# Last routing steps, three payload buffers and a second product by row halves in a gated cross-attention and mixture-of-experts kernel

## The chip, the cores and the metric

One program runs on one core of a Trainium2 chip. The metric is the device time of an execution in microseconds (us). The engines are TensorE (PE; its weight loads stand apart as PEld), VectorE (DVE), ScalarE (ACT), GpSimd (POOL) and SyncE (SP), which issues most DMAs. Each engine runs its own instructions in order and waits on semaphores for the others.

## What is computed

There are 8 batches of 256 rows of width 256, and a context of 120 rows for each.

```
x = x + tanh(g_xattn) * attention(layernorm(x), ctx, ctx, mask)     # 16 heads; logits = tanh(q.k * scale / 4) * exp(log_C)
z = layernorm(x)
gate_logits = z @ W_gate                                            # 8 experts
top_w, top_idx = top_k(gate_logits, 2);  top_w = softmax(top_w)
for e in range(8):
    h = gelu(z @ W_in[e] + b_in[e])                                 # 256 -> 1024
    out += combine[..., e] * (h @ W_out[e] + b_out[e])              # 1024 -> 256
x = x + tanh(g_ffn) * out
```

## The kernel before

**First half.** A software pipeline of steps handles batch b's scores and values in step b, the projection, residual and second norm of batch b-1, and the routing of batch b-2. In each step ACT computes tanh and exp of the scores (L490, L500, two halves each), copies the turned queries (L475), the attention values (L483) and the turned second norm (`xn2_turned`, L507). DVE adds the residual (L638), takes its statistics, and `norm2` (L648) writes the normalized rows into a payload buffer `pay[b % 2]`. PE turns them (`turn_xn2`, L971) and ACT copies the result. PE multiplies with the gate (L1068), DVE picks the two experts (`choose`, L658 to L676), and PE counts by two small matmuls (`rank`, L1079 and L1080) which place of its expert each row gets. DVE's `slots` (L683 to L707) makes the row numbers. POOL computes the reciprocal root of the variance (`rstd`, L348 and L350), the exponential of the gap of the two logits (`choice`, L354) and the weights in the payload (L361 to L365), and `send` issues four indirect DMAs for each batch (L370), which scatter the payload rows into `slot_rows`, a DRAM tensor with a region for each expert. `norm2(b)` may write its buffer only after the four DMAs of batch b-2 have landed (`sent`).

**Second half.** Rows come back in tiles of 256 (two row halves of 128, called s), 19 of them here. For a tile, PE turns `xs` (L971), DVE splits the turned rows into a high and a low part (`turned`, L846 and L848), PE does the first product (L1130, 48 matmuls), ACT applies the gelu twice for each of four pairs of 128 columns (L558: high part `hid_parts`, full `hid`), DVE subtracts to get the low part (`low`, L869), PE does the second product with the high parts (L1144, 32 matmuls) and then the low parts (L1152, 16 matmuls), DVE evicts a row half each (L885), and POOL adds the rows into the output by an indirect DMA (L442). While a tile runs, DVE also splits half of the next expert's weights (L748 to L763).

**Turn-over.** The first two tiles, of experts 0 and 1, start before the routing of the last two batches (6 and 7) is done: those steps stand among the matmuls of tile 0. The order of everything is written out by hand. Banks of PSUM are shared: `rank` of batch 6 wrote bank 6 and of batch 7 bank 7, the same banks as the two row halves of the second product:

```
            pe.wait_ge(xn2_t_done, B)
            turn_slots(1)
            pe.wait_ge(rank_read, B)
            second_product_high(0, 0)
```

DVE counts `rank_read` up in `slots` (L697). On POOL the last two steps are `choice(6)`, `rstd(7)`, `send(6)`, then `choice(7)`, `send(7)`.

## Time and profile before

| what | value |
|---|---|
| median of 3 runs | 354.15 us (352.54 to 356.06) |
| the profiled execution | 353.65 us, span 351.7 us |
| PE busy | 322.6 us (92%) |
| DVE busy | 260.0 us (74%) |
| ACT busy | 195.3 us (56%) |
| POOL busy | 135.0 us (38%) |
| mean granted TensorE clock | 0.978 |

The profile is of one execution; its own time is 1.95 us above its span. The first half runs to about 105 us, the turn-over to 121 us, and from there on tile follows tile; the last matmul ends near 342 us.

### The profile page before, as it was taken

The numbers are of one execution on the slowest core, as the hardware profiler recorded it, in microseconds if no ns is written. First come the engines' busy times: TensorE is split into PE (matmuls) and PEld (weight loads), VectorE is DVE, ScalarE is ACT, GpSimd is POOL, SyncE is SP. The second block draws the span as 40 slices with busy tenths as digits, with TensorE's granted clock in tenths as the row PEclk, the third lists the DMA queues.
The fourth block names the chain that finished last, engine by engine and source line by source line (L and its number), as shares of the span: only waits on it lengthen the run. The fifth ranks groups of instructions, "written<-read, shape, count | busy, mean of one in ns | idle before, by whom it ended". The sixth has DMA issues, their size and how long they took to land.

```text
span 351.7 us, 9511 instructions
## 1 busy us (share of the span) xinstructions
PE 322.6 (92%) x3364; PEld 300.7 (85%) x3364; DVE 260.0 (74%) x706; ACT 195.3 (56%) x369; POOL 135.0 (38%) x181
## 2 busy tenths in 40 slices
PE   7599987998898699999999999999999999999980
PEld 7467776676667699999999999999999999999980
DVE  2766887986797595558987798898789887975560
ACT  1698887778776524652564356336633663366330
POOL 2433376756565643331243123312331343033302
PEclk9699999999999989999999999999999999999997
DMA  6999742255137424375285294482339233223212
GB/s 177 321 275 306 251 144 101 78 177 203 62 107 238 169 93 91 62 223 141 30 245 131 69 273 62 120 241 30 62 94 265 30 60 76 43 34 60 48 15 30
DMA packets 35309, 46.03 MB, mean 131 GB/s; under 512 B 3151, under 2 KB 31055, under 8 KB 35151
## 3 DMA queue, kind: packets, MB, share of 16 engines
q1 hardware_dynamic: 24456, 30.57, 28.9%
q0 software_dynamic: 7088, 9.51, 15.5%
q10 hardware_dynamic: 3735, 5.55, 5.1%
q8 instruction: 20, 0.33, 0.4%
q14 instruction: 10, 0.08, 0.1%
HBM read 29.49 MB, written 16.13 MB: 130 GB/s over the span
## 4 chain that ended last, share of the span: by engine, by line
PE 60%; DVE 13%; issue 7%; ACT 7%; POOL 6%; DMA 5%; DVEq 2%; POOLq 0%
PE bank L1130 25%; PE bank L1144 18%; PE bank L1152 9%; DMA slot_rows<-pay,slot_i 4%; ACT probs L500 3%; PE bank L971 3%; POOL slot_rows L370 3%; DVE hid_parts L869 2%; ACT probs L490 2%; POOL rstd L350 2%; DMA x_all<-x 1%; DVE bn L586 1%; PE bank L1014 1%; PE bank L1046 1%; PE bank L996 1%
## 5 line engine op out<-in xcount | busy, mean ns | idle before, releaser
L558 ACT ACTIVATE hid_parts<-bank,b_in_now 128x256 fp32r<-128x256 f32 x152 | 66.2, 506 | 113.1 <-PE bank L1130 113.0
L442 POOL DMA_INDIRECT out<-y_sb,dest_i x38 | 63.5, 1670 | 154.1 <-DVE y_sb L885 148.3
L1130 PE MATMUL bank<-xs_t,w_in_sb 128*128 128x256 f32 x912 | 112.0, 281 | 0.0
L1130 PEld LDWEIGHTS bank<-xs_t,w_in_sb 128*128 128x128 f32 x912 | 109.4, 188 | 0.0
L1144 PE MATMUL bank<-w_out_sb,hid_parts 128*128 128x256 f32 x608 | 78.1, 287 | 2.9 <-DVE base L697 2.9
L1144 PEld LDWEIGHTS bank<-w_out_sb,hid_parts 128*128 128x128 f32 x608 | 74.8, 192 | 3.2 <-DVE base L697 3.2
L869 DVE TENSOR_TENSOR hid_parts<-hid,hid_parts 128x512 fp32r<-128x512 f32 x76 | 51.8, 687 | 24.5 <-ACT hid L558 24.5
L558 ACT ACTIVATE hid<-bank,b_in_now 128x256 f32<-128x256 f32 x152 | 66.8, 518 | 0.0
L1152 PE MATMUL bank<-w_out_sb,hid_parts 128*128 128x256 f32 x304 | 39.8, 282 | 0.3 <-DVE hid_parts L869 0.2
L370 POOL DMA_INDIRECT slot_rows<-pay,slot_i x32 | 34.1, 1067 | 10.6 <-issue 7.0
L1152 PEld LDWEIGHTS bank<-w_out_sb,hid_parts 128*128 128x128 f32 x304 | 37.5, 188 | 0.8 <-DVE hid_parts L869 0.7
L490 ACT ACTIVATE probs<-bank,scal 120x2048 f32<-120x2048 f32 x16 | 31.5, 1966 | 12.0 <-PE bank L996 12.0
L500 ACT ACTIVATE probs<-probs,key_bias,scal 120x2048 f32<-120x2048 f32 x16 | 33.6, 2100 | 0.6 <-DVE key_bias L781 0.6
L885 DVE SCALAR_TENSOR_TENSOR y_sb<-bank,wgt,b_wgt 128x256 f32<-128x256 f32 x38 | 16.9, 480 | 3.8 <-PE bank L1152 3.1
L996 PE MATMUL bank<-q_t,keys 32*120 32x256 f32 x384 | 16.3, 301 | 3.6 <-ACT probs L490 2.1
L1046 PE MATMUL bank<-wo_sb,att_t 128*128 128x256 f32 x64 | 15.8, 389 | 4.0 <-DVE top_i L662 2.7
L753 DVE TENSOR_TENSOR w_in_sb<-w_in_raw,w_in_sb x14 | 17.2, 1226 | 2.2 <-DVE hid_parts L869 1.7
L348 POOL TENSOR_SCALAR ve<-mv 128x2 f32<-128x2 f32 x16 | 3.9, 246 | 38.5 <-DVE mv L590 38.5
L996 PEld LDWEIGHTS bank<-q_t,keys 32*120 32x120 f32 x384 | 12.9, 185 | 6.5 <-issue 3.9
L1014 PE MATMUL bank<-probs,ones_pad 120*32 120x128 f32 x512 | 18.2, 285 | 0.2 <-ACT probs L500 0.2
L1046 PEld LDWEIGHTS bank<-wo_sb,att_t 128*128 128x128 f32 x64 | 11.5, 189 | 6.8 <-issue 2.8
L1023 PE MATMUL bank<-probs,vals 120*32 120x256 f32 x256 | 17.2, 388 | 0.0
(127 smaller groups left out, 366.0 us busy)
## 6 DMA issues: line engine op xcount, KB each, us to landing
w_in_raw<-w_in SPq DMA_DIRECT2D x6, 1024.0 KB, 5.7
w_out_raw<-w_out SPq DMA_DIRECT2D x6, 1024.0 KB, 9.7
xs<-slot_rows SPq DMA_DIRECT2D x20, 260.0 KB, 2.7
slot_rows<-pad SPq DMA_DIRECT2D x17, 260.0 KB, 5.6
w_in_raw<-w_in ACTq DMA_DIRECT2D x2, 1024.0 KB, 7.3
out<-x_all SPq DMA_DIRECT2D x8, 256.0 KB
w_out_raw<-w_out ACTq DMA_DIRECT2D x2, 1024.0 KB, 9.4
keys_raw<-keys_dram SPq DMA_DIRECT2D x8, 240.0 KB, 10.3
```

The costliest lines, as they stand in the source:

```text
L370: pool.indirect_dma_start(out=slots_dram, out_offset=bass.IndirectOffsetOnAxis(ap=slot_i[b % 2][:, k, s:s + 1], axis=0), in_=pay[b % 2][:, ...
L442: pool.indirect_dma_start(out=out, out_offset=bass.IndirectOffsetOnAxis(ap=dest_i[:, s:s + 1], axis=0), in_=y_sb[:, s, :], in_offset=None, ...
L490: act.activation(probs[:, b % 2, c * CH:(c + 1) * CH, :], SC[0:NK, :, :].rearrange("k r (h q) -> k (r h) q", q=S), ACT.Tanh, scale=scal2[0 ...
L500: act.activation(both, both, ACT.Exp, bias=key_bias[:, b:b + 1], scale=scal2[0:NK, 1:2]).then_inc(exp_done, 1)
L558: ins = act.activation(out[:, 2 * m + k, :], HB[m][:, k * SLOT:(k + 1) * SLOT], ACT.Gelu, bias=b_in_now[i][:, 2 * m + k:2 * m + k + 1])
L869: dve.tensor_tensor(hid_parts[:, 1, 2 * m:2 * m + 2, :], hid[:, 2 * m:2 * m + 2, :], hid_parts[:, 0, 2 * m:2 * m + 2, :], ALU.subtract).th ...
L996: ins = pe.matmul(SC[0:NK, r, p * S:(p + 1) * S], k[rows, k_part, c * PH + p, :], q[rows, q_part, c, :], start=((k_part, q_part) == PARTS[ ...
L1014: ins = pe.matmul(SV[r * ROWS:(r + 1) * ROWS, :], ones_pad[:, v, :], probs[:, b % 2, h, s * P:(s + 1) * P], start=(v == 0), stop=(v == SUM ...
L1046: ins = pe.matmul(AT[:, s * D:(s + 1) * D], att_t[:, c, s * P:(s + 1) * P], wo_sb[:, c, :], start=(c == 0), stop=(c == DC - 1))
L1130: ins = pe.matmul(HB[m // 2][:, (m % 2) * SLOT:(m % 2 + 1) * SLOT], w_in_sb[i][:, w_part, c, m * P:(m + 1) * P], xs_t[:, x_part, c, :], st ...
L1144: pe.matmul(YB[s][:, 0:D], hid_parts[:, 0, m, s * P:(s + 1) * P], w_out_sb[i][:, w_part, m, :], start=(m == 0 and w_part == 0), stop=False)
L1152: ins = pe.matmul(YB[s][:, 0:D], hid_parts[:, 1, m, s * P:(s + 1) * P], w_out_sb[i][:, 0, m, :], start=False, stop=(m == FC - 1))
```

## The change

- There are three payload and row-number buffers (`PAYS = 3`) with three `sent` semaphores, so `norm2(b)` waits for the scatters of batch b-3.
- `rank` of batch 6 writes bank 6 and of batch 7 bank 5 (`AT`), which the second product doesn't use. PE waits for `rank_read` of 7 batches, no longer 8, ahead of tile 0's second product.
- On POOL `rstd(7)` comes ahead of `choice(6)`, and `choice(7)` stands between the second and the third scatter of batch 6.
- In the first half's steps `scores(b + 1, 0)` goes ahead of `rank(b - 2)` on PE.
- DVE: the three instructions for `key_bias` move ahead of `norm1(0)`; `attend(7)` goes between the two halves of `turned(0)`; `low` of pairs 1, 2 and 3 of tile 0 goes ahead of, between and behind `slots(7)` and `turned(1)`; in the loop all `low` parts go ahead of `turned(t + 1)`.
- PE: the second product goes by row halves: all 16 high matmuls of half 0, 8 of half 1, the 8 low ones of half 0, the other 8 high ones of half 1, its 8 low ones. In tile 1 the turning of the next rows stands behind the first 24. Half 0 waits for the previous tile's eviction of half 0 alone.

```diff
@@ buffers and banks
+    PAYS = 3
-        pay = pair_of(lambda i: sb(f"pay{i}", [P, ST, PAY]))
+        pay = [sb(f"pay{i}", [P, ST, PAY]) for i in range(PAYS)]
         def rank_bank(b):
-            return AT if b < LATE else bank[:, 6 + b - LATE, :]
+            return AV if b == LATE else AT
+        def sent_by(i, b):
+            return 16 * TOPK * ST * ((b + PAYS - 1 - i) // PAYS)
@@ POOL
+                        if choose_next and k == 0 and s == ST - 1:
+                            choice(b + 1)
-            for b in range(3, B + 2):
+            for b in range(3, B):
                 step(b)
+            rstd(B - 1, mv2, ve2, mv2_done, ve2_done, rstd2, rstd2_done)
+            choice(B - 2)
+            send(B - 2, choose_next=True)
+            send(B - 1)
@@ DVE
             def norm2(b):
-                if b >= 2:
-                    dve.wait_ge(sent[b % 2], (b // 2) * (16 * TOPK * ST))
+                if b >= PAYS:
+                    dve.wait_ge(sent[b % PAYS], sent_by(b % PAYS, b))
             last = B - 1
-            turned(0)
-            attend(last)
+            turned(0, between=last)
...
             choose(last)
+            low(1, 0)
             slots(last)
+            low(2, 0)
             turned(1)
+            low(3, 0)
             keep_tail(1)
-            for m in range(1, HP):
-                low(m, 0)
@@ DVE, the loop over tiles
-                    low(1, t)
+                    for m in range(1, HP):
+                        low(m, t)
                     turned(t + 1)
-                    low(2, t)
                     if more:
                         low_w_out(1 - i, half, t)
-                    low(3, t)
@@ PE
+                if b + 1 < B:
+                    scores(b + 1, 0)
                 if 0 <= b - 2:
                     rank(b - 2)
-                if b + 1 < B:
-                    scores(b + 1, 0)
+            def high_rows(i, t, s, ms):
+                if ms[0] == 0:
+                    pe.wait_ge(y_sb_done, t * SS + s if later(t, 1) else 1)
+                for m in ms:
+                    if m % 2 == 0 and s == 0:
+                        pe.wait_ge(gelu_high, t * HP + (m // 2 + 1))
+                    for w_part in range(2):
+                        pe.matmul(YB[s][:, 0:D], hid_parts[:, 0, m, s * P:(s + 1) * P],
+                                  w_out_sb[i][:, w_part, m, :], start=(m == 0 and w_part == 0), stop=False)
+            def low_rows(i, t, s):
+                for m in range(FC):
+                    if m % 2 == 0 and s == 0:
+                        pe.wait_ge(hid_low, t * HP + (m // 2 + 1))
+                    ins = pe.matmul(YB[s][:, 0:D], hid_parts[:, 1, m, s * P:(s + 1) * P],
+                                    w_out_sb[i][:, 0, m, :], start=False, stop=(m == FC - 1))
+                ins.then_inc(y_done, 1)
+            def second_product(i, t, turn_next=None):
+                high_rows(i, t, 0, range(FC))
+                high_rows(i, t, 1, range(HP))
+                if turn_next is not None:
+                    turn_slots(turn_next)
+                low_rows(i, t, 0)
+                high_rows(i, t, 1, range(HP, FC))
+                low_rows(i, t, 1)
-            pe.wait_ge(rank_read, B)
-            second_product_high(0, 0)
-            second_product_low(0, 0)
+            pe.wait_ge(rank_read, LATE + 1)
+            second_product(0, 0)
```

POOL at the turn-over, from the end of batch 5's scatters to those of batch 7. Here ve2, rstd2 are of batch 7, pay0 of batch 6 and pay1 of batch 7. Before:

```order
L370 DMA slot_rows<-pay1,slot_i1 20480x260 x4
L354 TENSOR_TENSOR egap<-euler,gap 128x2
L348 TENSOR_SCALAR ve2<-mv2 128x2
L350 TENSOR_TENSOR rstd2<-ve2,minus_half 128x2
L361 TENSOR_SCALAR pay0<-den,scal2 128x2
L362 COPY pay0<-idx 128x2
L363 COPY pay0<-tok_id 128x2
L365 TENSOR_TENSOR pay0<-pay0,egap 128x2
L370 DMA slot_rows<-pay0,slot_i0 20480x260 x4
L354 TENSOR_TENSOR egap<-euler,gap 128x2
L361 TENSOR_SCALAR pay1<-den,scal2 128x2
```

After:

```order
L375 DMA slot_rows<-pay2,slot_i2 20480x260 x4
L353 TENSOR_SCALAR ve2<-mv2 128x2
L355 TENSOR_TENSOR rstd2<-ve2,minus_half 128x2
L359 TENSOR_TENSOR egap<-euler,gap 128x2
L366 TENSOR_SCALAR pay0<-den,scal2 128x2
L367 COPY pay0<-idx 128x2
L368 COPY pay0<-tok_id 128x2
L370 TENSOR_TENSOR pay0<-pay0,egap 128x2
L375 DMA slot_rows<-pay0,slot_i0 20480x260 x2
L359 TENSOR_TENSOR egap<-euler,gap 128x2
L375 DMA slot_rows<-pay0,slot_i0 20480x260 x2
L366 TENSOR_SCALAR pay1<-den,scal2 128x2
```

The reciprocal root of batch 7 has moved ahead of batch 6's `egap`, and batch 7's `egap` ahead of two of batch 6's four scatters.

DVE from the member flags of batch 7 on (the rows from den to slot_i1 are its `slots`, hid_parts are the low parts of tile 0, xs_t is the turning of tile 1). Before:

```order
L676 TENSOR_TENSOR member<-onehot 128x16
L683 TENSOR_SCALAR den<-egap 128x2
...
L707 CAST slot_i1<-slot_f 128x4
L846 CAST xs_t<-bank 128x512
L848 TENSOR_TENSOR xs_t<-bank,xs_t 128x512
L853 COPY tail<-xs 128x8
L869 TENSOR_TENSOR hid_parts<-hid,hid_parts 128x512 x3
L891 TENSOR_TENSOR w_in_sb1<-w_in_raw1,w_in_sb1 128x1024
L830 TENSOR_TENSOR filled<-base,first_row 128x8
```

After:

```order
L687 TENSOR_TENSOR member<-onehot 128x16
L881 TENSOR_TENSOR hid_parts<-hid,hid_parts 128x512
L694 TENSOR_SCALAR den<-egap 128x2
...
L718 CAST slot_i1<-slot_f 128x4
L881 TENSOR_TENSOR hid_parts<-hid,hid_parts 128x512
L856 CAST xs_t<-bank 128x512
L860 TENSOR_TENSOR xs_t<-bank,xs_t 128x512
L881 TENSOR_TENSOR hid_parts<-hid,hid_parts 128x512
L865 COPY tail<-xs 128x8
L903 TENSOR_TENSOR w_in_sb1<-w_in_raw1,w_in_sb1 128x1024
L840 TENSOR_TENSOR filled<-base,first_row 128x8
```

One low part stands ahead of `slots`, one behind it, and the last behind the turning.

PE, tile 1 (expert 1), from its first product to the end of its second. Before:

```order
L1130 MATMUL bank<-xs_t,w_in_sb 128x256 x48
L1144 MATMUL bank<-w_out_sb,hid_parts 128x256 x32
L971 MATMUL bank<-ident,xs 128x128 x4
L1152 MATMUL bank<-w_out_sb,hid_parts 128x256 x16
L1196 TENSOR_LOAD plan
```

After:

```order
L1141 MATMUL bank<-xs_t,w_in_sb 128x256 x48
L1155 MATMUL bank<-w_out_sb,hid_parts 128x256 x24
L982 MATMUL bank<-ident,xs 128x128 x4
L1162 MATMUL bank<-w_out_sb,hid_parts 128x256 x8
L1155 MATMUL bank<-w_out_sb,hid_parts 128x256 x8
L1162 MATMUL bank<-w_out_sb,hid_parts 128x256 x8
L1212 TENSOR_LOAD plan
```

The first low matmul has moved 8 matmuls forward, and so has the turning of tile 2's rows.

## Rows read from the trace of the kernel before

**Rows 1.** The page's chain that ended last, by line (share of the span).

```profile
PE bank L1130 25%; PE bank L1144 18%; PE bank L1152 9%; DMA slot_rows<-pay,slot_i 4%; ACT probs L500 3%; PE bank L971 3%; POOL slot_rows L370 3%; DVE hid_parts L869 2%; ACT probs L490 2%; POOL rstd L350 2%; DMA x_all<-x 1%; DVE bn L586 1%; PE bank L1014 1%; PE bank L1046 1%; PE bank L996 1%
```

**Rows 2.** Timeline (start, us, instruction, [idle before <- releaser]): POOL, DVE, `norm2` of batches 2 and 4.

```profile
53.34 0.71 POOL L350 TENSOR_TENSOR rstd<-ve,minus_half 128x2 f32<-128x2 f32 x1
55.55 0.78 DVE L648 TENSOR_SCALAR pay<-x_all,mv,rstd 128x256 f32<-128x256 f32 x2 [1.55 <-DMA slot_rows<-pay,slot_i]
...
78.16 0.71 POOL L350 TENSOR_TENSOR rstd<-ve,minus_half 128x2 f32<-128x2 f32 x1
79.78 0.73 DVE L648 TENSOR_SCALAR pay<-x_all,mv,rstd 128x256 f32<-128x256 f32 x2 [0.97 <-DMA slot_rows<-pay,slot_i]
```

**Rows 3.** Timeline: PE and ACT behind those norms.

```profile
57.08 0.60 ACT L507 ACTIVATE xn_t<-bank 128x512 f32<-128x512 f32 x1 [1.88 <-PE bank L971]
...
80.58 0.66 PE L971 MATMUL bank<-ident,pay 128*128 128x128 f32 x4 [0.76 <-DVE pay L648]
81.27 0.60 ACT L507 ACTIVATE xn_t<-bank 128x512 f32<-128x512 f32 x1 [1.25 <-PE bank L971]
```

**Rows 4.** Waits of PE for the residual ahead of a rank (us in total, times, longest).

```profile
PE bank L1079 <- DVE x_all L638: 2.0, 4, 0.6
```

**Rows 5.** Timeline: first exp on ACT, and PE at that time.

```profile
14.18 2.10 ACT L500 ACTIVATE probs<-probs,key_bias,scal 120x2048 f32<-120x2048 f32 x1 [0.60 <-DVE key_bias L781]
...
15.20 1.11 PE L971 MATMUL bank<-ident,xn 128*128 128x128 f32 x4
```

**Rows 6.** Timeline: PE at the turn-over.

```profile
105.78 1.99 PE L1046 MATMUL bank<-wo_sb,att_t 128*128 128x256 f32 x8 [0.92 <-DVE att_t L632]
...
112.96 0.66 PE L971 MATMUL bank<-ident,pay 128*128 128x128 f32 x4 [1.07 <-DVE pay L648]
...
117.64 0.60 PE L971 MATMUL bank<-ident,xs 128*128 128x128 f32 x4
121.17 5.60 PE L1144 MATMUL bank<-w_out_sb,hid_parts 128*128 128x256 f32 x32 [2.94 <-DVE base L697]
```

**Rows 7.** Timeline: POOL at the turn-over.

```profile
110.33 0.72 POOL L354 TENSOR_TENSOR egap<-euler,gap 128x2 f32<-128x2 f32 x1 [1.29 <-DVE gap L666]
111.36 0.71 POOL L350 TENSOR_TENSOR rstd<-ve,minus_half 128x2 f32<-128x2 f32 x1
114.80 1.09 POOL L370 DMA_INDIRECT slot_rows<-pay,slot_i  x1 [0.73 <-POOL pay L365]
...
119.70 0.75 POOL L354 TENSOR_TENSOR egap<-euler,gap 128x2 f32<-128x2 f32 x1
```

**Rows 8.** Windows: busy us of PE, PEld, DVE, ACT, POOL, granted clock, DMA share, GB/s.

```profile
118.30:121.10 2.80, 0.00 (x0) 0.00 (x0) 0.58 (x6) 1.10 (x4) 1.90 (x4) 1.00 0.29 103
122.00:123.00 1.00, 1.00 (x6) 1.00 (x6) 0.96 (x4) 0.00 (x0) 0.54 (x1) 0.50 0.00 0
```

**Rows 9.** Timeline: a steady tile (ACT's last high gelu, PE's second product).

```profile
146.20 0.90 ACT L558 ACTIVATE hid_parts<-bank,b_in_now 128x256 fp32r<-128x256 f32 x2
...
146.35 4.04 PE L1144 MATMUL bank<-w_out_sb,hid_parts 128*128 128x256 f32 x32
150.23 2.07 PE L1152 MATMUL bank<-w_out_sb,hid_parts 128*128 128x256 f32 x16
```

**Rows 10.** Timeline: a POOL instruction beside a DVE one.

```profile
62.57 1.81 POOL L354 TENSOR_TENSOR egap<-euler,gap 128x2 f32<-128x2 f32 x1
...
63.12 1.22 DVE L723 CAST w_out_sb<-w_out_raw 128x2048 fp32r<-128x2048 f32 x1
```

**Rows 11.** Timeline: three starts of a first product in the loop, and DVE's last low part.

```profile
199.74 5.77 PE L1130 MATMUL bank<-xs_t,w_in_sb 128*128 128x256 f32 x48
...
209.86 0.68 DVE L869 TENSOR_TENSOR hid_parts<-hid,hid_parts 128x512 fp32r<-128x512 f32 x1
...
211.88 5.78 PE L1130 MATMUL bank<-xs_t,w_in_sb 128*128 128x256 f32 x48
...
223.62 5.92 PE L1130 MATMUL bank<-xs_t,w_in_sb 128*128 128x256 f32 x48
```

More of the change, by code:

```diff
@@ L275, in _ @@
                 base_rows(b)
-            for i in range(2):
-                sp.wait_ge(sent[i], 16 * TOPK * ST * ((CLOSED + 1 - i) // 2))
+            for i in range(PAYS):
+                sp.wait_ge(sent[i], sent_by(i, CLOSED))
             sp.wait_ge(klo_done, B // 2)
@@ L289, in _ @@
             end_with_pad(sp, 0, pad_out)
-            for i in range(2):
-                sp.wait_ge(sent[i], 16 * TOPK * NT // 2)
+            for i in range(PAYS):
+                sp.wait_ge(sent[i], sent_by(i, B))
             def load_slots(e):
@@ L782, in _ @@
                               ).then_inc(shift_done, 1)
+            norm1(0)
+            split_keys(0)
+            low_query(0)
+            dve.wait_ge(x_in[1], 16)
+            stats1(1)
+            norm1(1)
             dve.memset(tail[:, :, :], 0.0).then_inc(xs_free, 1)
@@ L840, in make_plan, with turned @@
                 dve.tensor_copy(plan[0:1, 3 * E:4 * E], n_tiles[0:1, :]).then_inc(plan_done, 1)
-            def turned(t):
+            def turned(t, between=None):
                 dve.wait_ge(tx_done, t + 1)
@@ L846, in turned @@
                 dve.tensor_copy(xs_t[:, 0, :, :], turned_x).then_inc(xs_high, 1)
+                if between is not None:
+                    attend(between)
                 dve.wait_ge(xs_high, t + 1)
@@ L1054, in turn_xn2 @@
                     pe.wait_ge(xn2_t_done, b)
-                turn(TQ, pay[b % 2]).then_inc(t2_done, 1)
+                turn(TQ, pay[b % PAYS]).then_inc(t2_done, 1)
             def gate(b):
@@ L1060, in gate @@
                     pe.wait_ge(av_kept, B)
-                if b < LATE:
+                else:
                     pe.wait_ge(x2_done, b + 1)
-                    if b >= 1:
+                    if 1 <= b < LATE:
                         pe.wait_ge(rank_read, b)
@@ L1135, in first_product @@
                         ins.then_inc(h_done, 1)
-            def second_product_high(i, t):
-                pe.wait_ge(y_sb_done, t * SS + 1)
-                for m in range(FC):
-                    if m % 2 == 0:
-                        pe.wait_ge(gelu_high, t * HP + (m // 2 + 1))
-                    for s in range(SS):
-                        for w_part in range(2):
-                            pe.matmul(YB[s][:, 0:D], hid_parts[:, 0, m, s * P:(s + 1) * P],
-                                      w_out_sb[i][:, w_part, m, :], start=(m == 0 and w_part == 0), stop=False)
@@ L1147, in second_product_low @@
-            def second_product_low(i, t):
-                for s in range(SS):
-                    for m in range(FC):
-                        if m % 2 == 0 and s == 0:
-                            pe.wait_ge(hid_low, t * HP + (m // 2 + 1))
-                        ins = pe.matmul(YB[s][:, 0:D], hid_parts[:, 1, m, s * P:(s + 1) * P],
-                                        w_out_sb[i][:, 0, m, :], start=False, stop=(m == FC - 1))
-                    ins.then_inc(y_done, 1)
+            def high_rows(i, t, s, ms):
[7 more added lines that the diff above has]
+                                  w_out_sb[i][:, w_part, m, :], start=(m == 0 and w_part == 0), stop=False)
```

29 lines of the change are left out of this document (10 added, 19 removed).

## The prediction

> **What bounds the kernel now.** I read the page's chain first. Three kinds of PE matmul make up half of it, and behind them stand the scatters of the payload with 4% and 3% [rows 1]: PE is the bound in the second half, and in the first half it is a chain through DVE, POOL and a DMA. So each stretch has to be read by the wait that ends last in it.
>
> In the first half the timeline shows `norm2` held by the scatters twice: for batch 2 it starts at 55.55 though POOL's reciprocal root was done at 53.34 + 0.71 = 54.05, and for batch 4 at 79.78 though it was done at 78.87 [rows 2]. Behind it PE's turning and ACT's copy wait: ACT stood idle 1.88 us and 1.25 us ahead of those two copies, PE 0.76 us ahead of the second turning [rows 3]. ACT works in order, so the exp behind the copy is late as well.
>
> At the turn-over PE waits three times: 0.92 us for `attend(7)`, 1.07 us for `norm2(7)`, and 2.94 us for `slots(7)` ahead of tile 0's second product [rows 6]. POOL sets the last one: `choice(7)` stands behind four scatters, from 114.80 to 119.70 [rows 7]. After that idle time the granted clock is 0.50, the lower of its two levels (1.2 GHz, against 2.4 GHz at 1.00) [rows 8], and the 32 matmuls take 5.60 us where the same 32 in a steady tile take 4.04 us [rows 6, 9].
>
> In the loop PE runs nearly without a gap. Its tiles start 11.74 us apart (211.88 to 223.62), but 12.14 us where a new expert's weights hold DVE up (199.74 to 211.88) [rows 11]; one other tile is like it.
>
> **Three payload buffers.** Norm 2 would start 0.1 us behind POOL's root. That hand-over is estimated from batch 7: root done at 111.36 + 0.71 = 112.07, PE's turning of the result at 112.96 [rows 6, 7], so 0.89 us for a norm of about 0.73 us and two hand-overs. For batch 2 that is 54.15 in place of 55.55, 1.4 us, and for batch 4 78.97 in place of 79.78, 0.8 us. ACT's idle times of 1.88 and 1.25 are longer than that, so all of it is passed on, and PE is free as well: for batch 4 its 0.76 us nearly cover the 0.8, and the next edit frees the rest. Everything behind moves with it, the scatters too. Sum **2.2 us**. The ends: nothing, if another link of the ring were as late, and 3.1 us, if both idle times of ACT went.
>
> **Scores ahead of rank.** PE waited 2.0 us in four steps for the residual ahead of a rank [rows 4], and the scores stood behind that. The scores come earlier by that wait, but ACT's next copy then waits for `norm2`, whose chain (residual, statistics, POOL's root) does not pass the rank. So I take 0.2 us of a possible 2.0. It can cost something if `slots` then waits for the rank, which now stands behind the scores; there the end is 0.1 us lost a step, the size of a hand-over.
>
> **key_bias.** The first exp waited 0.60 us for it, but PE was still turning queries until 15.20 + 1.11 = 16.31, and the exp was done at 16.28 [rows 5]; PE could not have used it sooner. Nothing; at best 0.6 us, and at worst some tenths if the mask were late for `norm1(0)`.
>
> **Turn-over.** `attend(7)` moves ahead of the subtraction of 0.69 us or so, of the same size as a low part (0.68 us [rows 11]): 0.7 of the 0.92 us go. `rstd(7)` moves ahead of `choice(6)`, whose 0.72 us and restart held it from 110.33 to 111.36 [rows 7]: 1.03 us earlier, so that `norm2(7)` is there about when PE has finished its matmuls, and the 1.07 us go with the few tenths left. The wait for `slots(7)` goes, 2.94 us: PE needs only batch 6's, which by its order on DVE lies ahead of `choose(7)`, itself earlier by all this. Sum 0.7 + 1.07 + 2.94 = 4.7 us. With the idle time the low clock should go: 5.60 - 4.04 = 1.56 us. Together 6.3 us.
>
> What comes late next? The low matmuls of half 0 now begin after 24 high ones, 24 x 3.88 / 32 = 2.9 us into the second product (3.88 is 146.35 to 150.23 [rows 9]), and need all four low parts 0.7 us later. In the old clock of the trace, PE's second product would start at 121.17 - 4.7, about 116.4, the first low matmul at 119.3 and the last pair is needed at 120.0. On DVE `slots(7)` stands between pairs 1 and 2: POOL's `choice(7)` comes after two scatters. The first scatter of batch 6 moves from 114.80 to about 113.1 (0.7 + 1.03 earlier); two of them and their gaps are half of the 4.9 us from 114.80 to 119.70, so the choice is at 115.5 and done at 116.3. `slots(7)` takes about 1.2 us (an estimate from the 119.70 + 0.75 = 120.45 at which it was released and the 121.17 at which PE was, plus its last three short instructions), then a low part, the two of `turned(1)` and another low part, 4 x 0.65 = 2.6: the last is ready at 120.1. So it meets PE to a tenth. The rows of tile 2 are asked for 8 matmuls (1 us) earlier, in a stretch in which PE has gained some 5 us but the scatters of batch 7 only some 2 to 3; I expect a few tenths there too. For these two and the tenths of restart I take 0.7 us off (the ends: 0 and 2.5). The turn-over is worth **5.6 us**.
>
> A row speaks against moving POOL's small instructions: one `choice` took 1.81 us where those of the turn-over took 0.72 and 0.75, and a DVE cast of 1.22 us ran beside it [rows 7, 10]. `choice(6)` would now run beside `norm2(7)`, `choice(7)` at the end of a low part. A neighbour of 0.7 us can cost about that much less what has passed, say 0.4 us, and this lies in the 0.7 taken off. The Trainium skill (GPSIMD Engine Reference, 1. Specifications) says that GpSimd shares its SBUF interfaces with VectorE and contends with it in a two-port mode or with two SBUF inputs. By that rule both choices would be stretched every time, by up to 1.81 - 0.72 = 1.1 us each, and the total would be 1.5 us higher than mine; the trace agrees with it for the row above and not for the two rows of the turn-over.
>
> **Row halves and low parts in the loop.** The number of matmuls is the same. Sixteen in a row into one bank are nothing new: the low ones stood so, at 2.07 us for 16 against 4.04 for 32 [rows 9]. High half 0 needs the fourth gelu pair after 12 matmuls, 146.35 + 12 x 0.121 = 147.80; it was there at 146.20 + 0.90 = 147.10 [rows 9]. So 0.7 us of cover stays where there were 2.1. In the late tile the last low part ended at 209.86 + 0.68 = 210.54 [rows 11]. With all low parts ahead of the turning it no longer has the turning's two instructions and a low part of the weights ahead of it, over 1.3 us, which is ahead of need. That returns 12.14 - 11.74 = 0.40 us twice: **0.8 us**. The turning ends later, but at 210.54 at the latest, by when the same instructions had ended in the old order, 1.3 us ahead of the next tile's start. In the last tile DVE has the turning behind its low parts, so the first eviction is late by some 0.2 us and hides behind POOL's two scatters; nothing. The ends: 0 and 1.0 gained.
>
> **Sum.** 2.2 + 0.2 + 5.6 + 0.8 = 8.8 us off the profiled execution's 353.65, 344.85. It lies 0.5 us below the median of the runs, so on their footing **345.3 us**.
>
> **Rivals.**
> *The new wait on the low parts.* `slots(7)` still waits for POOL, and pairs 2 and 3 stand behind it on DVE. If `choice(7)` is as late as the two scatters that remain behind it now were (2.4 us more), PE stops inside tile 0 instead of ahead of it, and the low clock can return: 345.3 + 2.4 = 347.7, with the clock 349.3. For it: no cover is left in the sum above. Against: POOL has nothing else to do there. 0.13.
> *The low clock stays.* The three idle times become several of some tenths, and the clock falls all the same: 345.3 + 1.6 = 346.9. Against: after the waits of 0.92 and 1.07 us it was 1.00 up to 121.10 [rows 6, 8]. 0.10.
> *The first half keeps its pace.* Another link of its ring is as late as the scatters, and the buffers do nothing: 347.5. For it: DVE's statistics, POOL's root and its weights follow one another closely. 0.08.
> *Slower: the gelus become the pace of every tile.* Half 0 takes a gelu pair every 4 matmuls, 0.48 us, where ACT gives one in about 1.4. If the fourth pair came later than the 0.7 us of cover by another 0.65 us, each of 19 tiles would stop: 19 x 0.65 = 12.4, 357.7. It decides from 0.7 + 8.8 / 19 = 1.2 us later than the row has it. Against: nothing in the change touches ACT's instructions or what they read, so its row should stand. 0.02.
> *The change does not do what it says*, PE waiting for batch 7's ranks all the same by some other semaphore: 345.3 + 4.5 = 349.8. 0.03.
>
> **How the numbers follow.** The forecast has 0.64. Its terms reach from 342.5 (no new waits, both of ACT's idle times gone: 345.3 - 0.7 - 0.9 - 1.2, half of what ranks and key_bias could give) to 347, and the first three rivals lie between 346.9 and 349.3; up to 348.5 no more than 2 in 10 are left out. A change of under 1% (3.5 us) cannot be told from none. Above 350.6 lie the gelu rival, part of the last one and of several together: faster 0.93, same 0.05, slower 0.02.
>
> **What would show it.** `norm2` without any wait for `slot_rows`; ACT's idle time ahead of its copies of the turned norms of batches 2 and 4 shorter by 2.2 us together; no PE gap over 0.5 us between the first product of tile 0 and its second, and a granted clock of 1.00 there; tile 2's first product about 8 us earlier than before; tiles 11.7 to 11.9 us apart with none of 12.1. A gap of PE ahead of a low matmul in tile 0 shows the first rival, gaps inside the high ones of all tiles the fourth. The forecast is wrong if the DVE order of tile 0 holds PE for over 2 us.

## The result, and the profile after

The changed kernel takes 351.31 us (median of 20 runs, 350.11 to 352.95) against 354.00 us (20 runs, 352.54 to 358.42) of the kernel before on the same chip: a ratio of 0.9923, 95% interval 0.9906 to 0.9940. The forecast was 345.3 us, range 342.5 to 348.5. The sign was right, the size was not: 2.7 us came of an expected 8.8, and the measured time lies above 350.6, where I had left 0.07. The ratios here and below leave out executions in a slower state, three of the twelve of run 5 (359.5 to 360.1 us) and one of the twelve of run 6 (356.8). The profiled execution of the changed kernel has a span of 349.2 us, that of before 351.7.

In the changed kernel the line numbers are a few higher: the first product is L1141 (before L1130), high matmuls of the second product L1155 (L1144), low ones L1162 (L1152), turning L982 (L971), scatters L375 (L370), `norm2` L659 (L648), low parts L881 (L869).

The page's chain and the totals of PE's waits first:

```profile
PE bank L1141 28%; PE bank L1155 19%; PE bank L1162 10%; PE bank L982 4%; ACT probs L511 4%; ACT probs L501 3%; PE bank L1057 2%; PE bank L1007 2%; DVE bn L597 2%; PE bank L1025 1%; DMA x_all<-x 1%; PE bank L1045 1%; PE bank L1034 1%; DVE x_all L649 1%; DVE q_t L630 1%
```

```profile
PE bank L982 <- DMA xs<-slot_rows: 4.6, 1, 4.6
```

The scatters of the payload (4%) and POOL's (3%) have left the chain [rows 1]. But a new wait of 4.6 us has come, a single one, for the rows of a tile, and the mean clock of the whole span is 0.971, lower than the 0.978 of before, not higher.

**First half.** The timeline of the changed kernel, `norm2` of batches 2 and 4 on DVE, and ACT's copies behind them:

```profile
53.81 0.74 DVE L659 TENSOR_SCALAR pay<-x_all,mv,rstd 128x256 f32<-128x256 f32 x2
77.19 0.73 DVE L659 TENSOR_SCALAR pay<-x_all,mv,rstd 128x256 f32<-128x256 f32 x2 [0.16 <-POOL rstd L355]
```

```profile
55.29 0.60 ACT L518 ACTIVATE xn_t<-bank 128x512 f32<-128x512 f32 x1 [1.03 <-PE bank L982]
78.68 0.60 ACT L518 ACTIVATE xn_t<-bank 128x512 f32<-128x512 f32 x1 [0.98 <-PE bank L982]
```

No norm waits for a DMA any more; they began at 55.55 and 79.78 [rows 2], now 1.74 and 2.59 us earlier. ACT's copies, at 57.08 and 81.27 [rows 3], came 1.79 and 2.59 us earlier; its idle time ahead of them fell by only 1.1 us together (I had named 2.2 as a sign), since what ACT does before them has become earlier as well.

**Turn-over.** PE's timeline from the last attention to tile 2's first product (L1141 at 105.33, 119.57, 138.34 are the first products of tiles 0, 1, 2):

```profile
102.69 1.99 PE L1057 MATMUL bank<-wo_sb,att_t 128*128 128x256 f32 x8 [0.41 <-DVE att_t L643]
...
105.33 2.40 PE L1141 MATMUL bank<-xs_t,w_in_sb 128*128 128x256 f32 x18
...
113.64 3.10 PE L1155 MATMUL bank<-w_out_sb,hid_parts 128*128 128x256 f32 x24
116.58 1.25 PE L1162 MATMUL bank<-w_out_sb,hid_parts 128*128 128x256 f32 x8
...
119.57 5.77 PE L1141 MATMUL bank<-xs_t,w_in_sb 128*128 128x256 f32 x48
125.17 3.00 PE L1155 MATMUL bank<-w_out_sb,hid_parts 128*128 128x256 f32 x24
132.75 1.12 PE L982 MATMUL bank<-ident,xs 128*128 128x128 f32 x4 [4.58 <-DMA xs<-slot_rows]
133.51 2.06 PE L1162 MATMUL bank<-w_out_sb,hid_parts 128*128 128x256 f32 x8
...
138.34 5.92 PE L1141 MATMUL bank<-xs_t,w_in_sb 128*128 128x256 f32 x48
```

The three waits of [rows 6] have shrunk to one of 0.41 us, and nothing stops PE between 105.33 and 128.2. Then it stops for 4.58 us in tile 1, ahead of the turning of tile 2's rows, and goes on at half speed: 8 matmuls take 2.06 us where they took 1.12 to 1.25 in tile 0. The windows there (busy us of PE, PEld, DVE, ACT, POOL, granted clock, DMA share, GB/s):

```profile
128.00:132.70 4.70, 0.17 (x2) 0.00 (x0) 0.00 (x0) 0.00 (x0) 2.04 (x2) 0.81 0.71 112
132.70:133.70 1.00, 0.95 (x5) 0.95 (x6) 0.00 (x0) 0.00 (x0) 0.00 (x0) 0.50 0.85 276
136.70:137.70 1.00, 1.00 (x6) 1.00 (x6) 0.00 (x0) 0.00 (x0) 0.99 (x1) 0.50 0.87 233
137.70:138.70 1.00, 1.00 (x11) 1.00 (x10) 0.16 (x1) 0.00 (x0) 0.56 (x1) 0.97 0.08 25
```

From 132.7 to 137.7 the clock is at the lower level; it fell at about 130.9, 2.7 us after PE had stopped (the mean of 128.0 to 132.7 is 0.81).

**The account.** With the starts of three tiles and the end of the span:

| from ... to | before | after | gained |
|---|---|---|---|
| start, first product of tile 0 | 108.42 | 105.33 | 3.1 |
| tile 0 to tile 1 | 108.42 to 128.53 = 20.11 | 105.33 to 119.57 = 14.24 | 5.9 |
| tile 1 to tile 2 | 128.53 to 140.24 = 11.71 | 119.57 to 138.34 = 18.77 | -7.1 |
| tile 2 to the end | 140.24 to 351.7 = 211.5 | 138.34 to 349.2 = 210.9 | 0.6 |

So 9.0 us had been gained by tile 1, more than I forecast, and 7.1 were given back within one tile: 4.6 of wait and 2.5 that come with the low clock. Tile 2's first product came 1.9 us earlier, where I had named about 8.

**What tile 2's rows wait for.** The chain of the changed kernel, followed back from there (start, us, what):

```profile
125.30 2.72 DMA slot_rows<-pay,slot_i
...
128.08 0.28 SPq L299
...
129.61 3.09 DMA xs<-slot_rows
...
132.75 1.12 PE bank L982 x4
```

and POOL's and DVE's timeline ahead of it:

```profile
117.28 1.25 POOL L370 TENSOR_TENSOR pay<-pay,egap 128x2 f32<-128x2 f32 x1
...
120.17 3.56 POOL L375 DMA_INDIRECT slot_rows<-pay,slot_i  x1 [0.30 <-issue]
124.03 0.96 POOL L375 DMA_INDIRECT slot_rows<-pay,slot_i  x1 [0.30 <-DVE y_sb L897]
125.30 1.24 POOL L375 DMA_INDIRECT slot_rows<-pay,slot_i  x1 [0.30 <-issue]
```

```profile
120.02 2.34 DVE L910 TENSOR_TENSOR w_out_sb<-w_out_raw,w_out_sb 128x1024 fp32r<-128x1024 f32 x2
122.29 0.60 DVE L887 TENSOR_SCALAR b_wgt<-b_out_sb,wgt 128x256 f32<-128x256 f32 x2
```

Batch 7's last scatter lands at 128.02, SP then loads its plan registers, asks for tile 2's rows at 129.61, and they are there at 132.70. In the kernel before, the last scatter began at 127.14 and the read was asked for at 131.45; the third line is of that read alone:

```profile
127.14 0.96 POOL L370 DMA_INDIRECT slot_rows<-pay,slot_i  x1 [0.30 <-issue]
```

```profile
131.45 0.40 SPq L299 DMA_DIRECT2D xs<-slot_rows  x1
```

```profile
DMA to landing us min/median/max: 2.7/2.7/2.7
```

Both have moved by 1.84 us. PE stood at the turning at 137.92 before and is there at 125.17 + 3.00 = 128.17 now, 9.75 us earlier: 9.0 gained and the 8 matmuls that the turning was moved forward. The rows of before landed 2.7 us after they were asked for, at 134.1, so PE had 3.8 us in hand. The read now takes 3.1 us, 0.4 longer, and 3.8 + 1.8 - 0.4 - 9.75 = -4.5. One of the four scatters, the second, took 3.56 us beside two subtractions for expert 1's weights (L910) and the two short bias products (L887) behind them.

### The profile page after: what moved, and what is told of

Read it like the earlier page. It is cut to its first block, busy times and chain, and to the rows that moved or that the text cites. A ratio compares the mean times of both kernels' runs of the same rounds, so it can differ in the third digit from the quotient of the medians.

```text
span 349.2 us, 9528 instructions
## 1 busy us (share of the span) xinstructions
PE 321.7 (92%) x3364; PEld 300.7 (86%) x3364; DVE 260.8 (75%) x706; ACT 195.6 (56%) x369; POOL 139.7 (40%) x181
## 4 chain that ended last, share of the span: by engine, by line
PE 68%; DVE 12%; ACT 8%; issue 4%; DMA 3%; POOL 2%; SPq 0%; DVEq 0%; POOLq 0%; ACTq 0%
PE bank L1141 28%; PE bank L1155 19%; PE bank L1162 10%; PE bank L982 4%; ACT probs L511 4%; ACT probs L501 3%; PE bank L1057 2%; PE bank L1007 2%; DVE bn L597 2%; PE bank L1025 1%; DMA x_all<-x 1%; PE bank L1045 1%; PE bank L1034 1%; DVE x_all L649 1%; DVE q_t L630 1%
## 5 line engine op out<-in xcount | busy, mean ns | idle before, releaser
L453 POOL DMA_INDIRECT out<-y_sb,dest_i x38 | 64.2, 1691 | 152.3 <-DVE y_sb L897 146.5
L1141 PE MATMUL bank<-xs_t,w_in_sb 128*128 128x256 f32 x912 | 111.9, 281 | 0.0
L1141 PEld LDWEIGHTS bank<-xs_t,w_in_sb 128*128 128x128 f32 x912 | 109.4, 188 | 0.0
L1155 PE MATMUL bank<-w_out_sb,hid_parts 128*128 128x256 f32 x608 | 80.4, 285 | 0.0
L1155 PEld LDWEIGHTS bank<-w_out_sb,hid_parts 128*128 128x128 f32 x608 | 75.4, 190 | 0.0
L881 DVE TENSOR_TENSOR hid_parts<-hid,hid_parts 128x512 fp32r<-128x512 f32 x76 | 50.8, 687 | 27.3 <-ACT hid L569 27.3
L1162 PE MATMUL bank<-w_out_sb,hid_parts 128*128 128x256 f32 x304 | 43.6, 287 | 0.0
L1162 PEld LDWEIGHTS bank<-w_out_sb,hid_parts 128*128 128x128 f32 x304 | 40.0, 194 | 0.1
L375 POOL DMA_INDIRECT slot_rows<-pay,slot_i x32 | 36.0, 1126 | 9.7 <-issue 6.3
L856 DVE CAST xs_t<-bank 128x512 fp32r<-128x512 f32 x20 | 13.7, 683 | 6.0 <-PE bank L982 6.0
L774 DVE TENSOR_TENSOR w_out_sb<-w_out_raw,w_out_sb x14 | 17.0, 1214 | 0.0
```

Source lines behind the costliest of these rows:

```text
L375: pool.indirect_dma_start(out=slots_dram, out_offset=bass.IndirectOffsetOnAxis(ap=slot_i[i][:, k, s:s + 1], axis=0), in_=pay[i][:, s, :], ...
L453: pool.indirect_dma_start(out=out, out_offset=bass.IndirectOffsetOnAxis(ap=dest_i[:, s:s + 1], axis=0), in_=y_sb[:, s, :], in_offset=None, ...
L881: dve.tensor_tensor(hid_parts[:, 1, 2 * m:2 * m + 2, :], hid[:, 2 * m:2 * m + 2, :], hid_parts[:, 0, 2 * m:2 * m + 2, :], ALU.subtract).th ...
L1141: ins = pe.matmul(HB[m // 2][:, (m % 2) * SLOT:(m % 2 + 1) * SLOT], w_in_sb[i][:, w_part, c, m * P:(m + 1) * P], xs_t[:, x_part, c, :], st ...
L1155: pe.matmul(YB[s][:, 0:D], hid_parts[:, 0, m, s * P:(s + 1) * P], w_out_sb[i][:, w_part, m, :], start=(m == 0 and w_part == 0), stop=False)
L1162: ins = pe.matmul(YB[s][:, 0:D], hid_parts[:, 1, m, s * P:(s + 1) * P], w_out_sb[i][:, 0, m, :], start=False, stop=(m == FC - 1))
```

## The experiments

Ten kernels. The kernel before, timed beside them, had a median of 355.51 us with runs 1 to 4, 354.31 with 5 to 8 and 354.08 with 9 and 10, so ratios are compared, not times, where 1 us matters (0.01 of a ratio is 3.5 us; the changed kernel has 0.9923). A single run has no interval. Times within a trace are compared where both traces agree up to that place; some are shifted by up to 1.0 us as a whole.

**1. The turning later.** In tile 1 the turning of tile 2's rows stands behind 40 matmuls in place of 24 (in the kernel before it stood behind 32).

```
-                if turn_next is not None:
-                    turn_slots(turn_next)
                 low_rows(i, t, 0)
                 high_rows(i, t, 1, range(HP, FC))
+                if turn_next is not None:
+                    turn_slots(turn_next)
```

> The changed kernel with one edit: in tile 1 PE turns tile 2's rows behind 40 matmuls of the second product, no longer behind 24. Theory A (the rows of tile 2 arrive late because POOL's scatters of batch 7 and SP's steps behind them end late, and PE in its order waits for them with work left): 16 matmuls, 1.9 us, move ahead of the wait, so PE's gap of 4.6 us becomes 2.7 and the total falls by 1.9 to 3.5 us, the upper end if the clock falls for less long: 347.8 to 349.4. Theory B (the second product by row halves is itself slower in tile 1, the wait being covered by something else): no change, 351.3.

348.71 us (6 runs, 347.94 to 349.77), ratio to before 0.9832 (0.9791 to 0.9873). The wait has shrunk by the 16 matmuls, as PE's timeline shows, and the clock still falls:

```profile
132.80 1.01 PE L982 MATMUL bank<-ident,xs 128*128 128x128 f32 x4 [2.70 <-DMA xs<-slot_rows]
133.46 2.06 PE L1162 MATMUL bank<-w_out_sb,hid_parts 128*128 128x256 f32 x8
135.32 6.48 PE L1141 MATMUL bank<-xs_t,w_in_sb 128*128 128x256 f32 x48
```

The rows are no earlier (asked for at 129.68); PE has work in front of the wait. Tile 2 starts 3.0 us earlier than in the changed kernel, part of which is given back in its first product (6.48 us for 5.92).

**2. The weights' low half later.** DVE makes the two subtractions L910 behind the eviction and the next tile's numbers, not ahead of them.

```
-            for c in range(2):
-                low_next_w_out(c)
             rows_out(0, 0)
             meta(1, 1)
+            for c in range(2):
+                low_next_w_out(c)
```

> The changed kernel with one edit on DVE: the two low-part subtractions of expert 1's second weights stand behind tile 0's evictions and tile 1's metadata, no longer ahead. Theory A1 (POOL's second scatter of batch 7, 3.56 us, is held by those two DVE instructions that run at the same time): it takes some 1.0 to 1.5 us, tile 2's rows arrive about 2 us earlier, the total falls by 2 to 4 us, to 347.3 to 349.3. Theory A2 (the scatter is slow by itself or by the DMA queue): it stays at 3.5 us and the total at 351.3.

348.15 us (6 runs, 346.89 to 348.76), ratio 0.9815 (0.9773 to 0.9857). The timeline of POOL, SP and PE:

```profile
120.21 1.28 POOL L375 DMA_INDIRECT slot_rows<-pay,slot_i  x1 [0.30 <-issue]
...
127.41 0.40 SPq L304 DMA_DIRECT2D xs<-slot_rows  x1
```

```profile
130.74 0.66 PE L982 MATMUL bank<-ident,xs 128*128 128x128 f32 x4 [2.52 <-DMA xs<-slot_rows]
```

```profile
130.70:131.70 1.00, 0.96 (x8) 0.96 (x9) 0.26 (x1) 0.00 (x0) 0.00 (x0) 1.00 0.69 222
```

The scatter is 2.28 us shorter, the read is asked for 2.20 us earlier, PE waits 2.06 us less, and the clock stays at 1.00. So the subtractions held the scatter, and by this the whole chain to tile 2.

The trace is of the shortest of the six executions. That one and another (346.89 and 346.96 us) have a mean clock of 0.985 over the whole span; the other four (348.14 to 348.76) have 0.976 to 0.979. Where the clock was low in those four is not recorded. So the 2.52 us of wait left the clock at 1.00 in the traced execution, which doesn't show that it did in all.

**3. SP's loads first.** SP loads the plan registers before it waits for the scatters.

```
-            for i in range(PAYS):
-                sp.wait_ge(sent[i], sent_by(i, B))
...
+                if all_sent:
+                    for i in range(PAYS):
+                        sp.wait_ge(sent[i], sent_by(i, B))
```

> The changed kernel with one edit on SP: it reads the two registers of expert 0 from the plan before it waits for the last scatters, no longer after. Theory A: the 1.5 us between the landing of the scatters and the issue of tile 2's load become some 0.2, the gap of PE shrinks by 1.4 us and the total with it: 349.9. If something else than SP's steps holds the load (the pad's landing), no change.

349.93 us (6 runs, 348.33 to 350.63), ratio 0.9859 (0.9816 to 0.9903). SP's and PE's timeline:

```profile
129.10 0.40 SPq L304 DMA_DIRECT2D xs<-slot_rows  x1
```

```profile
132.14 1.03 PE L982 MATMUL bank<-ident,xs 128*128 128x128 f32 x4 [3.32 <-DMA xs<-slot_rows]
```

The last scatter began at 125.94, the read was asked for at 129.10: 3.16 us between them where the changed kernel has 4.31, so 1.15 us less. PE's wait is 3.32 us, 1.26 less, and the low clock follows it, for a shorter time: from about 132.3 to 135.7, where the changed kernel has 130.9 to 137.7. Tile 1 to tile 2 took 16.8 us in place of 18.8, so of the 2.0 us gained 1.3 are wait and 0.7 clock.

**4. All three.**

> The changed kernel with all three edits. Theory A: tile 2's rows arrive at 132.7 - 2.3 - 1.5 = 128.9 and PE asks for them at 130.0, so no gap is left, the granted clock stays at 1.00 and all 7 us that the turn-over lost again come back: 344.3 to 345. If the next thing late is DVE's turning of the rows, 1 to 2 us of it stay: 346.

The three edits together. 345.72 us (6 runs, 345.13 to 346.17), ratio 0.9743 (0.9703 to 0.9783): faster than either kernel. PE's timeline has no wait for the rows, and its clock does not fall:

```profile
130.88 0.63 PE L982 MATMUL bank<-ident,xs 128*128 128x128 f32 x4
...
133.02 6.02 PE L1141 MATMUL bank<-xs_t,w_in_sb 128*128 128x256 f32 x48 [0.57 <-DVE xs_t L860]
```

```profile
131.00:133.00 2.00, 1.45 (x13) 1.25 (x11) 1.42 (x4) 0.00 (x0) 0.00 (x0) 1.00 0.46 108
```

The rows are no longer late; what comes next is DVE's turning of them, with 0.57 us, less than the 1 to 2 us that I had named for this case. My forecast had a ratio of 345.3 / 354.15 = 0.975; it takes these three edits to get there.

**5. Two payload buffers.** The changed kernel with `PAYS = 2`.

> The changed kernel with two payload buffers again. In the changed kernel the first half is 2.7 us shorter than before up to the turn-over. If that is the payload buffers, as the prediction put it (2.2 us of the waits for the scatters of batches 0 and 2), norm 2 waits for slot_rows twice again and everything behind it comes 2 us later: 353.3. The rival: the earlier scores alone did it, norm 2's waits are hidden: 351.3 to 351.8.

353.80 us (nine of the 12 runs; 354.19 with all), ratio 0.9979 (0.9955 to 1.0003). Waits of DVE, and PE's timeline at the turn-over:

```profile
DVE pay L659 <- DMA slot_rows<-pay,slot_i: 5.8, 3, 4.2
```

```profile
106.71 2.40 PE L1141 MATMUL bank<-xs_t,w_in_sb 128*128 128x256 f32 x18
...
114.07 1.12 PE L982 MATMUL bank<-ident,pay 128*128 128x128 f32 x4 [3.89 <-DVE pay L659]
```

By the ratios the third buffer carries 0.0056 x 354 = 2.0 of the 2.7 us, and it would be more if tile 2's rows did not wait for the scatters (here PE waits 1.8 us for them and not 4.6). It does so not only where I had looked: 4.2 of the 5.8 us are batch 7's norm, which the rest of the change asks for early. In the kernel before PE waited 1.07 us for that norm [rows 6], behind POOL's root. But the scatters of batch 5 had landed only 0.1 us ahead of it (the last 4.0 us after its start at 108.07, so at 112.07; the norm began at 112.17), so without a third buffer an earlier root would have gained next to nothing there.

For the first half the trace says less than I had taken. With two buffers tile 0 starts at 106.71, 1.4 us behind the changed kernel's 105.33 and 1.7 us ahead of the 108.42 of before; the first scatter of all stands at 43.0 to 43.2 in the three traces. So the third buffer is worth 1.4 us there and not 2.2, and the other edits 1.7.

**6. The ranks' bank alone.** The kernel before, with batch 7's ranks in a bank of their own.

```
-            return AT if b < LATE else bank[:, 6 + b - LATE, :]
+            return AV if b == LATE else AT
...
-            pe.wait_ge(rank_read, B)
+            pe.wait_ge(rank_read, LATE + 1)
```

> The kernel before with one part of the change: the ranks of batches 6 and 7 go to banks 6 and 5 and PE waits for seven batches' ranks ahead of tile 0's second product. The 2.94 us of waiting for slots(7) go in front of the second product. Theory A: PE then stops at the first low part of tile 0 instead, since on DVE slots(7) and the turning of tile 1 still stand ahead of low parts 1 to 3 (the last at 124.9), and the clock falls there: gain 1 to 2 us, 352.0 to 353.0. Theory B: all of the prediction's 2.94 + 1.56 us are in this one edit: 349.5.

352.96 us (11 of the 12 runs; 353.15 with all), ratio 0.9961 (0.9933 to 0.9989). The wait of 2.94 us is gone, as PE's and DVE's timeline show, with waits of other kinds in its place:

```profile
113.98 0.66 PE L971 MATMUL bank<-ident,pay 128*128 128x128 f32 x4 [1.76 <-DVE pay L648]
...
116.51 2.91 PE L1130 MATMUL bank<-xs_t,w_in_sb 128*128 128x256 f32 x12
...
120.52 4.00 PE L1144 MATMUL bank<-w_out_sb,hid_parts 128*128 128x256 f32 x32
124.35 3.05 PE L1152 MATMUL bank<-w_out_sb,hid_parts 128*128 128x256 f32 x16
```

```profile
113.19 0.73 DVE L648 TENSOR_SCALAR pay<-x_all,mv,rstd 128x256 f32<-128x256 f32 x2 [2.04 <-DMA slot_rows<-pay,slot_i]
```

The low clock came already after the 1.76 us, at about 116.0, when PE had been at work again for 2 us (12 matmuls of the first product in 2.91 us). The edit touches nothing that this wait stands for: norm 2 of batch 7 stood 2.04 us for the scatters of batch 5, which landed later in this execution than in that of before. The 16 low matmuls, 2.08 us before, took 3.05, since the low parts stand behind `slots(7)` on DVE. By itself the bank is worth 0.0039 x 354 = 1.4 us (0.4 to 2.4 by the interval); the low parts' wait is the next link, and the change takes it away by its order on DVE.

**7. The loop's orders alone.** The kernel before, with low parts ahead of the turning on DVE and row halves on PE, from tile 2 on.

> The kernel before with the loop's part of the change alone, for the tiles from the third on: PE's second product by row halves, and DVE's low parts ahead of the turning. By the prediction's term it takes away the waits for the last low part: 0.8 us less, 353.2, no tile start more than 11.95 us behind the one before. Rival: a row half at a time makes PE wait for the gelus: the tiles get longer, 354 or more.

352.98 us (12 runs), ratio 0.9977 (0.9950 to 1.0004), which doesn't tell it from none. The trace does: tiles 2 to 18 start from 141.45 to 330.23, 188.78 us for 16 intervals, where before has 140.24 to 329.97, 189.73. No interval is longer than 11.90 us; 0.95 us gained.

**8. One subtraction later.** The changed kernel with only the second of L910 moved behind `meta`.

> The changed kernel with one of the two low-part subtractions of expert 1's second weights later, the other in its place. If each of them holds the scatter of batch 7 that starts beside them for its own 1.1 us, the second scatter takes 3.56 - 1.1 = 2.4 us; if it is held until DVE has a stretch without a large instruction at all, it stays near 3.5 or ends with the evictions; if a single one is not enough to hold it, 1.3.

350.32 us (one run), and POOL's second scatter:

```profile
120.30 2.42 POOL L375 DMA_INDIRECT slot_rows<-pay,slot_i  x1 [0.30 <-issue]
```

3.56, 2.42 and 1.28 us with two, one and no subtraction beside it: 1.14 us each, about an instruction's own length (1.21). The 1.28 us are not a scatter alone: in run 2 the two bias products L887 run beside it (120.05 to 120.65). With no long instruction ahead of it a scatter takes 0.96 us, as the third one here and in the changed kernel, and the first of a batch up to 1.09.

**9. Copies for subtractions.** DVE copies the raw weights at that place and subtracts nothing, so this kernel leaves out the low half of expert 1's output weights.

```
-                dve.tensor_tensor(w_out_sb[1][:, 1, half, :], w_out_raw[1][:, half, :], w_out_sb[1][:, 0, half, :],
-                                  ALU.subtract).then_inc(next_low, 1)
+                dve.tensor_copy(w_out_sb[1][:, 1, half, :], w_out_raw[1][:, half, :]).then_inc(next_low, 1)
```

> The changed kernel with the two subtractions that make the low half of expert 1's output weights replaced by plain copies of the raw weights, of the same 128x1024 size, at the same place; this leaves the low part of W_out[1] wrong (it holds the raw weights) and nothing else. Question: what in DVE's instruction holds POOL's second scatter. Theory A (two inputs from SBUF hold it): the copies read one, so the scatter takes 1.3 us or so instead of 3.56, the read of the rows is asked for some 2.2 us earlier, PE's wait for tile 2's rows falls from 4.6 to 2.5 us, and the time from 351.3 to about 348. Theory B (any long DVE instruction on SBUF holds it): 3.56 minus what the copies are shorter, some 2.4 to 3.6 us, and a time of 350 to 351. A single look.

349.32 us (one run). POOL's and DVE's timeline:

```profile
120.38 2.48 POOL L375 DMA_INDIRECT slot_rows<-pay,slot_i  x1 [0.30 <-issue]
```

```profile
120.21 1.28 DVE L910 CAST w_out_sb<-w_out_raw 128x1024 fp32r<-128x1024 f32 x2
```

The copies take 0.675 us each and hold the scatter by 2.48 - 1.28 = 1.2 us, to about their end at 121.5. So theory A falls: an instruction with one input holds it as well. In runs 8, 9 and the changed kernel the scatter ends 1.37 us after the last of these instructions (121.34, 121.49 and 122.36), and 0.84 us after the bias products that follow them (121.87, 122.01 and 122.89). In run 2, with the bias products alone, it ends 0.84 us after them too (121.49 and 120.65). So it waits for these as well, about 0.5 us; what counts is how long the whole row of DVE's instructions runs.

**10. Edits 2 and 3 without the later turning.**

> The changed kernel with the two subtractions of expert 1's output weights behind the first rows' sends and SP's register loads ahead of its wait, but tile 2's rows turned behind 24 matmuls as in the changed kernel. Each of the two edits alone has brought the read of the rows forward (2.2 us and 0.5 us). Theory A (the edits add up, and the turning's place is worth only what of the wait is left): PE's wait for the rows is 2.5 - 0.5 = 2.0 us, with no low clock behind it, and the time about 347.6, 1.9 us above the kernel with all three edits (345.7). Theory B (the register loads were already hidden once the weights are later): the wait stays 2.5 us and the time 348.1. If the low clock comes back all the same, 349.5 or more.

347.39 us (4 runs, 346.80 to 347.88), ratio 0.9821 (0.9786 to 0.9856). The wait is 1.77 us and no low clock follows: theory A, to 0.2 us. Between this kernel and the fourth stands the turning's place. It is worth 1.7 us by the medians and 0.0078 x 354 = 2.8 by the ratios, whose intervals reach some 1.3 us to either side; in the traces tile 1 to tile 2 takes 13.7 us here (120.25 to 133.96) and 12.5 there (120.54 to 133.02), the 1.8 us of wait less the 0.6 that came new.

```profile
130.63 0.66 PE L982 MATMUL bank<-ident,xs 128*128 128x128 f32 x4 [1.77 <-DMA xs<-slot_rows]
133.96 5.92 PE L1141 MATMUL bank<-xs_t,w_in_sb 128*128 128x256 f32 x48
```

## Why the prediction was wrong

**The step that failed** is in the part on the turn-over, under what comes late next: "The rows of tile 2 are asked for 8 matmuls (1 us) earlier, in a stretch in which PE has gained some 5 us but the scatters of batch 7 only some 2 to 3; I expect a few tenths there too". For this and the waits for low parts I took 0.7 us off, with ends 0 and 2.5. The runs show 4.6 us of wait and some 2.5 us more at the low clock, 7.1 us against the kernel before. Three things were wrong in that sentence.
- *PE's gain there* was not 5 us. By my own sum it was 2.2 + 0.2 + 6.3 = 8.7 at the start of tile 1; it was 9.0. The 5 left out what the first half and the clock gave. This is the largest of the three.
- *The scatters' gain* was 1.8 us in place of 2 to 3. The order puts two subtractions of 1.21 us beside the second scatter, and they hold it 2.28 us (3.56 to 1.28, run 2). I had weighed this against the two `choice`s, at 0.4 us, and not against the scatters. Without it they would have gained 4.1 (125.30 to 123.06 in run 2, and the 1.84).
- *The cover* was not read. PE was at the turning 3.8 us after the rows had landed. 5 + 1 - 2.5 = 3.5 would nearly have used it up, so the few tenths fit my numbers; with PE's true gain the wait is there even with fast scatters (2.5 us in run 2).

Put right with what was on hand, PE's 8.7, the scatters' 2.5 and the 3.8, the step would have read 8.7 + 1 - 2.5 - 3.8 = 3.4 us of wait: 345.3 + 3.4 - 0.3 = 348.4 (of the 0.7 taken off, 0.4 was for POOL's small instructions). With the low clock behind it, 1.6 us in the rows of before, it is 350.0, and with the 2.5 us that the changed kernel shows 350.9, against 351.3 measured.

The trace of before also had the row that warns of the second point. The third scatter of batch 5 took 1.62 us beside a subtraction of the same size, and the third of batch 7, at 125.41, 1.42 us, where 0.96 is usual:

```profile
106.15 1.62 POOL L370 DMA_INDIRECT slot_rows<-pay,slot_i  x1 [0.30 <-issue]
```

```profile
105.72 1.22 DVE L891 TENSOR_TENSOR w_in_sb<-w_in_raw,w_in_sb 128x1024 fp32r<-128x1024 f32 x1
```

Runs 1 to 4 and 10 settle that this is where the gain went: each edit takes away its own part of the wait (1.9, 2.1 and 1.3 us), and with all three the ratio is 0.9743. That this is near my 0.975 doesn't make the forecast right: it takes three edits that the change doesn't have.

**Which rival came nearest?** None was this one. *The new wait on the low parts* has the right form (a stop inside a tile, and the clock behind it), but that wait did not occur: the low matmuls of tile 0 began at 116.58 and 118.61 with no idle time. It does occur where the ranks' bank is moved alone, about 1 us in run 6 (16 low matmuls in 3.05 us for 2.08). In *the low clock stays* the clock fell in tile 1, not in tile 0, and for one long wait, not for several short ones. The gelu rival fell: the loop's tiles are 11.7 to 11.9 us apart.

**Point by point.**
- *Payload buffers, scores and attend*: 2.2 + 0.2 + 0.7 = 3.1 us up to tile 0, measured 3.1. That the sum fits is luck: by run 5 the buffers gave 1.4 in place of 2.2, and the rest 1.7 in place of 0.9. `attend(7)` gave 0.5 (0.92 to 0.41), not 0.7. Some 0.4 of the 1.7 comes from `key_bias`, which I had at nothing (the attention of batch 0 is left at 25.19 and not 25.58); no run moves it alone. The error there: I looked at the first exp's own users. ACT works in order, and PE stood 0.15 us at 20.65 before for the second exp, which has moved from 18.51 to 18.07.
- *Turn-over up to tile 1*: 1.07 + 2.94 + 1.56 = 5.6, measured 5.9, the few tenths of restart among it. The low parts held PE nowhere. The 1.07 us among them are the third buffer's as much as the earlier root's, since in the kernel before the scatters of batch 5 landed at 112.07, when the root was done too.
- *Third buffer*: the mechanism is right (no norm waits for a scatter), the 2.2 us too much for the first half, and the account incomplete. Run 5 shows that the turn-over rests on it too (4.2 us of DVE's wait for batch 7).
- *Loop*: 0.8, measured 0.90 in the changed kernel and 0.95 in run 7.
- *The last tile*, at nothing: 0.3 us lost. The first of the last two scatters starts 0.58 us behind PE's end, before 0.36. They can hide nothing, since they end the kernel themselves.
- *POOL beside DVE*: the row that I held against moving POOL's small instructions [rows 10] was the warning that mattered, for another instruction. I read the two rows of the turn-over [rows 7] as speaking against the rule; they don't, since no long DVE instruction ran beside them (DVE stood still from 116.7 to 120.5, and had only instructions of at most 0.2 us at 110.3). The two `choice`s took 0.68 and 0.77 us, as before; `pay` took 1.25 us beside L903, where 0.18 is usual, and the second scatter 3.56 us. The Trainium skill (SBUF — State Buffer, Who interferes with whom) says that a VectorE instruction with two SBUF inputs contends with a GpSimd instruction that reads SBUF, and that a plain copy does so in a two-port mode, the loser standing still for the whole instruction. The trace agrees for the second scatter: it ends 0.84 us after DVE's instructions do, behind subtractions and copies alike (run 9). For the fourth scatter of the runs 2, 4 and 10 it agrees for one instruction, but not for two in a row (below).

## What to carry to other kernels

When several edits shorten one engine's path, add up their gain at every later point where that engine meets another chain, and set it against the cover that stood there and the gain of that chain; the cover of a wait that the profile doesn't show has to be read from the landing time of what is waited for. An early position of a consumer is worth nothing by itself, and it can cost a stall and the clock. Ahead of moving a long DVE instruction, look at which POOL instructions then run beside it, DMA issues included. A sum that comes out right doesn't show that its terms are: take one edit back out, and see what its term was worth.
